# Wide attention scores on four quarters of TensorE, the bias product behind the second k and first v, and the grouped k's lower half spread by GpSimd

**Trace summary.** How to read it: one execution, slowest core, us unless ns; L and a number is a source line. 1 busy time by engine, 2 the same in 40 slices (tenths; PEclk the granted TensorE clock), 3 DMA queues, 4 the chain that set the end, 5 groups by cost and what they waited for, 6 DMA issues and landing times.

```text
span 745.0 us, 19122 instructions
## 1 busy us (share of the span) xinstructions
PE 712.2 (96%) x5733; PEld 564.4 (76%) x5733; DVE 554.1 (74%) x2563; ACT 614.6 (82%) x2547; POOL 359.8 (48%) x436
## 2 busy tenths in 40 slices
PE   7989999999999999999999999999999999899996
PEld 6767877777777787877777786778787777677774
DVE  6466676676766766667898988898989898667673
ACT  4897887877988877778899999999999999677782
POOL 5563543433555433344456676847565555333331
PEclk8999999999999999999999999999999999999999
DMA  6394665555667555554677798868777777655543
GB/s 221 96 271 156 191 192 171 177 174 166 207 216 227 169 168 172 162 164 148 209 231 235 219 281 235 258 215 249 227 234 230 234 233 227 193 164 176 161 152 113
DMA packets 182774, 147.60 MB, mean 198 GB/s; under 512 B 13616, under 2 KB 145808, under 8 KB 182672
## 3 DMA queue, kind: packets, MB, share of 16 engines
q1 hardware_dynamic: 182016, 146.33, 63.6%
q10 hardware_dynamic: 656, 0.06, 0.1%
HBM read 79.22 MB, written 67.11 MB: 196 GB/s over the span
## 4 chain that ended last, share of the span: by engine, by line
PE 67%; DVE 15%; issue 8%; ACT 3%; POOL 3%; DMA 2%; SPq 1%; ACTq 0%; POOLq 0%
PE ps_p L531 12%; PE ps_p L533 11%; PE ps_p L532 11%; PE ps_o L680 10%; PE ps_s L639 10%; PE ps_y L531 4%; DVE probs L1031 4%; DVE ps_s L1014 3%; PE ps_y L533 2%; PE ps_y L532 2%; ACT probs L854 2%; DVE o_hl L1042 2%; PE ps_s L650 2%; DVE nmax L1014 2%; PE ps_o L687 2%
## 5 line engine op out<-in xcount | busy, mean ns | idle before, releaser
L854 ACT ACTIVATE probs<-ps_s,nmax 128x128 f32<-128x128 f32 x1024 | 366.8, 387 | 97.9 <-DVE nmax L1014 92.9
L480 POOL TENSOR_TENSOR probs<-probs,rden 128x512 f32<-128x512 f32 x252 | 262.7, 1043 | 351.9 <-DVE rden L1025 350.4
L1014 DVE CUSTOM_DVE_ANT_0 ps_s<-ps_s,bias 128x128 f32<-128x128 f32 x768 | 200.0, 324 | 114.1 <-issue 114.1
L854 ACT ACTIVATION_READ_ACCUMULATOR probs<-ps_s,nmax 128x1 f32 x1024 | 230.7, 225 | 0.0
L1031 DVE STREAM_TRANSPOSE probs<-probs 128x512 f32<-128x512 f32 x252 | 174.9, 694 | 3.4 <-POOL probs L480 3.2
L639 PEld LDWEIGHTS ps_s<-k_sb,q_sb 64*128 64x128 f32 x1536 | 93.2, 187 | 33.9 <-ACT probs L854 23.5
L680 PE MATMUL ps_o<-probsT,v_sb 128*64 128x128 f32 x1504 | 102.8, 279 | 12.9 <-DMA probsT<-blocks 7.3
L639 PE MATMUL ps_s<-k_sb,q_sb 64*128 64x128 f32 x1536 | 111.6, 285 | 1.7 <-ACT probs L854 1.2
L1014 DVE DVE_READ_ACCUMULATOR2_ANT nmax<- 128x1 f32 x768 | 110.5, 144 | 0.0
L680 PEld LDWEIGHTS ps_o<-probsT,v_sb 128*64 128x64 f32 x1504 | 80.5, 136 | 30.3 <-issue 14.8
L1042 DVE TENSOR_TENSOR o_hl<-ps_o,o_hl 128x512 fp32r<-128x512 f32 x94 | 64.7, 688 | 23.9 <-ACT o_hl L828 23.4
(11 more groups left out here) (126 smaller groups left out, 1106.1 us busy)
## 6 DMA issues: line engine op xcount, KB each, us to landing
blocks<-probs SPq DMA_DIRECT2D x252, 256.0 KB, 2.5
probsT<-blocks SPq DMA_DIRECT2D x504, 128.0 KB, 2.8
raw<-in_raws SPq DMA_DIRECT2D x28, 256.0 KB, 3.9
raw<-in_raws SPq DMA_DIRECT2D x24, 192.0 KB, 3.1
xT<-in_x SPq DMA_DIRECT2D x4, 256.0 KB, 4.6
out_x<-xT SPq DMA_DIRECT2D x4, 256.0 KB, 3.5
v_sb<-in_rows ACTq DMA_DIRECT2D x1, 49.5 KB, 3.1
tok_i<-in_tokens ACTq DMA_DIRECT2D x1, 1.5 KB, 2.6
```

The source lines that it names most:

```text
L480: pool.tensor_tensor(p, p, rden[:, n % 4, :].unsqueeze(1).unsqueeze(3).to_broadcast([P, NB32, 4, BL]), ALU.mult).then_inc(norm_done, 1)
L854: last = act.activation(dst, src, ACT.Exp, scale=scale, bias=nmax[:, n % 4, j:j + 1], accum_out=den[:, n % 4, j:j + 1])
L1014: last = dve.tensor_tensor_reduce(sc, sc, bias[:, layer, :], 1.0, FAR, ALU.add, ALU.min, nmax[:, n % 4, j:j + 1])
```

**Starting point.**

- time, median of 3 runs: 747.03 us (746.17 to 749.65)
- the profiled execution: its time, its span: 746.86 us, 745.0 us
- busy in the span: PE, PEld, DVE, ACT, POOL: 712.2, 564.4, 554.1, 614.6, 359.8 us
- granted TensorE clock, mean: 0.993

**Computes.**

```python
def wide(x, ctx, mask_A, mask_B, Wq, Wk, Wv, Wo, bo, tokens_A, tokens_B):
    q, k, v = x @ Wq, ctx @ Wk, ctx @ Wv            # split into 16 heads of 64
    logits = einsum('bhqd,bhkd->bhqk', q, k) * 64 ** -0.5
    col_bias = zeros((128, 128))                    # two products of a mask and a column choice
    col_bias = col_bias.at[:, tokens_A].set((-20 * (1 - mask_A))[:, None])
    col_bias = col_bias.at[:, tokens_B].set((-20 * (1 - mask_B))[:, None])
    probs = softmax(logits + col_bias)
    return einsum('bhqk,bhkd->bhqd', probs, v) @ Wo + bo + x

def narrow(x, cond, wq, wk, wv, wo, norm_w):
    xn = rmsnorm(x, norm_w)
    q, k, v = xn @ wq, cond @ wk, cond @ wv         # q: 4 groups x 4 heads of 8; k, v: 4 heads of 8
    attn = softmax(einsum('btgrd,bsgd->bgrts', q, k) * 8 ** -0.5)
    return x + einsum('bgrts,bsgd->btgrd', attn, v) @ wo
```

**Patch.** The scores of a wide head and sample, before one matmul of 64 rows x 128 columns of weights, become two of 64 x 64. The bias product is issued behind the pieces of slot 0 (the second k and the first v) instead of ahead of them. VectorE writes the lower half of the narrow k in one operation to a new buffer `nk_lo`, and GpSimd multiplies it by four columns of 0 and 1 flags into the four copies; the copies are no longer cleared at the start.

```diff
         bias = sb("bias", [P, WIDE, T])
         bo_sb = sb("bo_sb", [P, WIDE])
         nw_sb = sb("nw_sb", [P, 1])
-        flags_sb = sb("flags_sb", [P, 2])
+        flags_sb = sb("flags_sb", [P, 2 + KV])
 
 
         nw_hl = sb("nw_hl", [P, 2, 8, P], F32R)
         nk = sb("nk", [P, 2, KV, NT], F32R)
         nq = sb("nq", [P, REP, NT], F32R)
         nh = sb("nh", [P, 512], F32R)
+        nk_lo = sb("nk_lo", [P, NT], F32R)
 
 
         nv = sb("nv", [P, NB, KV, 2 * VPAD + RD])
@@ -298,6 +299,7 @@
         written, crossed = [sem(f"written{i}") for i in range(PR // 2)], [sem(f"crossed{i}") for i in range(PTR // 2)]
         o_ready, o_hi, o_lo = sem("o_ready"), sem("o_hi"), sem("o_lo")
         no_hi, no_lo = sem("no_hi"), sem("no_lo")
+        nk_ready = sem("nk_ready")
         made, nh_hi, used = sem("made"), sem("nh_hi"), [sem(f"used{i}") for i in range(PRING)]
         y_ready, x_done = sem("y_ready"), sem("x_done")
         xs_hi, xs_lo = sem("xs_hi"), sem("xs_lo")
@@ -461,7 +463,6 @@
             pool.iota(iota_i[:, :], pattern=[[1, T]], base=0, channel_multiplier=0).then_inc(ident_ready, 1)
             pool.wait_ge(ident_ready, 2)
             pool.memset(ones[:, :], 1.0).then_inc(ident_ready, 1)
-            pool.memset(nk[:, :, :, :].bitcast(F32), 0.0).then_inc(cleared, 1)
             pool.memset(nv[:, :, :, :], 0.0).then_inc(cleared, 1)
 
             def lower(j):
@@ -511,10 +512,25 @@
                 pool.tensor_tensor(no_hl[:, 1, :], no_sum[:, :], no_hl[:, 0, :].bitcast(F32), ALU.subtract)\
                     .then_inc(no_lo, 1)
 
+            def nk_spread(ng):
+
+                wait_used(pool, "nk", ng)
+                if ng > 1:
+                    pool.wait_ge(scores_ready, AT["n", ng - 2, REP - 1, 1] + 1)
+                elif ng == 0:
+                    pool.wait_ge(columns_loaded, 16 * 3)
+                shape = [P, KV, NT]
+                pool.tensor_tensor(nk[:, ng % 2, :, :], nk_lo[:, :].bitcast(F32).unsqueeze(1).to_broadcast(shape),
+                                   flags_sb[:, 2:2 + KV].unsqueeze(2).to_broadcast(shape), ALU.mult)\
+                    .then_inc(nk_ready, 1)
+
             for n in range(FIRST - 5, LAST):
                 for j in range(len(RAW)):
                     if RAW[j][0] == n and on_pool(j):
                         lower(j)
+                for piece in PIECES.get(n - 2, ()):
+                    if piece[0] == "nk":
+                        nk_spread(piece[1])
                 if n in NSUM:
                     n_lower(NSUM[n])
                 if n in NSQ:
@@ -627,17 +643,28 @@
                 three(bank_of("ny", ng)[:, 0:NT], (nw_hl[:, 0, 7, :], nw_hl[:, 1, 7, :]),
                       (no_hl[:, 0, :], no_hl[:, 1, :]), True, True).then_inc(made, 1)
 
-            def wide_scores(n):
-
+            def wait_scorable(n):
                 _, ws, p, _ = SLOTS[n]
                 wait(pe, exp_done, n + 2 - SRING)
                 wait_used(pe, "k", ws, p)
                 wait_used(pe, "q", ws, p)
+
+            def score(n, h, b, c, keys=T):
+
+                p = SLOTS[n][2]
+                part, at = slice(h * HD, (h + 1) * HD), b * T + c * HD
+                return pe.matmul(ps_s[(n + h) % SRING][c * HD:(c + 1) * HD, b * T:b * T + keys],
+                                 q_sb[part, p % 2, at:at + HD], k_sb[part, p % 2, b * T:b * T + keys], start=True,
+                                 stop=True)
+
+            def wide_scores(n):
+
+
+                wait_scorable(n)
                 for b in range(GB):
                     for h in range(2):
-                        part = slice(h * HD, (h + 1) * HD)
-                        mm = pe.matmul(ps_s[(n + h) % SRING][:, tok(b)], q_sb[part, p % 2, tok(b)],
-                                       k_sb[part, p % 2, tok(b)], start=True, stop=True)
+                        for c in range(2):
+                            mm = score(n, h, b, c)
                         if b == GB - 1:
                             mm.then_inc(scores_ready, 1)
 
@@ -645,7 +672,7 @@
                 _, ng, r, b = SLOTS[n]
                 wait(pe, exp_done, n + 1 - SRING)
                 if b == 0:
-                    wait_used(pe, "nk", ng)
+                    pe.wait_ge(nk_ready, ng + 1)
                     wait_used(pe, "nq", ng, r // 2)
                 pe.matmul(ps_s[n % SRING][:, :].rearrange("p (h t) -> p h t", h=KV), nq[:, r, tok(b)],
                           nk[:, ng % 2, :, tok(b)], start=True, stop=True).then_inc(scores_ready, 1)
@@ -697,14 +724,8 @@
             for n in range(FIRST, LAST):
                 if n == 0:
                     wide_scores(0)
-                    pe.wait_ge(ident_ready, 3)
-                    pe.wait_ge(rows_ready, WIDE)
-                    pe.matmul(ps_y[:, 0:WIDE * T], alpha[:, :], sel[:, :, :].rearrange("p l t -> p (l t)"), start=True,
-                              stop=True).then_inc(bias_made, 1)
                 if 0 <= n < NS:
                     if SLOTS[n][0] == "n":
-                        if SLOTS[n][1:] == (0, 0, 0):
-                            pe.wait_ge(cleared, 1)
                         narrow_scores(n)
                     elif SLOTS[n][3] == 0 and n:
                         wide_scores(n)
@@ -740,6 +761,11 @@
                         t_piece(*of)
                     else:
                         ny_piece(*of)
+                if n == 0:
+                    pe.wait_ge(ident_ready, 3)
+                    pe.wait_ge(rows_ready, WIDE)
+                    pe.matmul(ps_y[:, 0:WIDE * T], alpha[:, :], sel[:, :, :].rearrange("p l t -> p (l t)"), start=True,
+                              stop=True).then_inc(bias_made, 1)
 
         @block.scalar
         def _(act):
@@ -817,7 +843,7 @@
                 if ng:
                     act.wait_ge(o_ready, O_NTH["n", ng - 1, REP - 1] + 1)
                 else:
-                    act.wait_ge(cleared, 2)
+                    act.wait_ge(cleared, 1)
                 sign_used(act.activation(nv[:, :, :, VPAD:VPAD + RD], bank_of("nv", ng)[:, 0:NB * KV * RD]
                                          .rearrange("p (b h d) -> p b h d", b=NB, h=KV), ACT.Copy), "nv", ng)
 
@@ -957,13 +983,9 @@
 
             def nk_lower(ng):
                 dve.wait_ge(nh_hi, NH_NTH["nk", ng] + 1)
-                if ng > 1:
-                    dve.wait_ge(scores_ready, AT["n", ng - 2, REP - 1, 1] + 1)
-                for h in range(KV):
-                    part = slice(32 * h, 32 * h + 32)
-                    last = dve.tensor_tensor(nk[part, ng % 2, h, :], bank_of("nk", ng)[part, 0:NT],
-                                             nh[part, 0:NT].bitcast(F32), ALU.subtract)
-                sign_used(last, "nk", ng)
+                wait(dve, nk_ready, ng)
+                sign_used(dve.tensor_tensor(nk_lo[:, :], bank_of("nk", ng)[:, 0:NT], nh[:, 0:NT].bitcast(F32),
+                                            ALU.subtract), "nk", ng)
 
             def nq_lower(ng, i):
                 dve.wait_ge(nh_hi, NH_NTH["nq", ng, i] + 1)
@@ -1131,10 +1153,11 @@
             out[:, :, RD * i:RD * i + RD] = w.reshape(w.shape[0], KV, RD)
         return out.reshape(w.shape[0], P)
 
-    flags = _np.zeros((P, 2), a["x"].dtype)
+    flags = _np.zeros((P, 2 + KV), a["x"].dtype)
     for p in range(P):
         flags[p, 0] = RD ** -0.5 if p % 32 // RD >= 2 else 0.0
         flags[p, 1] = p % 32 // RD % 2
+        flags[p, 2 + p // 32] = 1.0
     wk, wq, wv, wo = (stacked(name) for name in ("Wk", "Wq", "Wv", "Wo"))
     nwq = a["L2_xattn_wq"].reshape(C, KV, REP, RD)
     ctx = a["ctx_2048"].reshape(B * T, KT, P).transpose(2, 1, 0)
```

**Forecast.** TensorE was taken as the limit from 100 to 200 us, and TensorE, ScalarE and VectorE together from 400 to 600 us. From 747 us, 5 for scores, 3 for the start and 1 for grouped k gave 738 us, range 729 to 749.

**Outcome.** Faster: a run takes 1.7% less time than it did.

| | before | changed |
|---|---|---|
| time, median of 4 runs | 746.60 us (745.85 to 749.65) | 735.06 us (732.80 to 736.12) |
| the profiled execution: time, span | 746.86 us, 745.0 us | 732.80 us, 730.9 us |
| matmul records, PE busy | 5733, 712.2 us | 7269, 703.5 us |

The ratio is 0.9834, 95% interval 0.9804 to 0.9863: 12.4 us faster by the ratio (0.0166 x 746.6), with 10 to 15 us in the interval. Times of one kernel scatter by several us with the granted clock of the execution; what that does to the comparison is worked out behind the experiments.

What follows compares the result with a forecast made beforehand.

Steps and rivals of the forecast that it cites:

- The limit: From 100 to 200 us TensorE alone is full, so shorter score groups help; from 400 to 600 us three engines share it.
- The quarters: Wide scores: 32 records on four quarters take 1.06 us instead of 1.16 us; 0.05 us taken 96 times, 5 us gained.
- The narrow k: Grouped k: VectorE's four operations become one, TensorE's 2.8 us wait goes, GpSimd gets about 2.1 us; net gain 1 us.
- The start: After the first scores, 12 matmuls, about 5 us, move into 3.4 us of TensorE idle time; 3 us counted as gain.
- The way to slower: Score groups: issuing twice the loads and matmuls holds a quarter's record to 0.034 us, the group to 1.33 us; 759 us.

**Why the prediction was right, and where it was not.**

The change made the kernel 12.4 us faster (ratio 0.9834, 0.9804 to 0.9863; 735.06 us), where 738 us was forecast. It has two main causes of about equal size, each measured alone against the kernel before: the rework of the narrow layer's k, 6.9 us (0.9882 to 0.9934), and the scores on quarters, 5.4 us (0.9904 to 0.9952). The bias product's new place alone gave 0.7 us, not distinguishable from none. Their sum, 13.0 us, is that of the whole change within its interval. Part of it is the granted clock: against runs of the kernel before at the same mean clock, the change is worth 9.5 us, the narrow k 5.7, the quarters 5.4 and the bias product's place -0.7; the other 3 us go with a mean clock of 0.995 against 0.991, and whether the change brought that clock or the executions had it by luck is open.

- **The limit.** The prediction said that TensorE alone is full from 100 to 200 us, so that a shorter score group shortens the run there. It does: with the quarters alone the kernel gained 0.060 us a group between the 10th and 45th of 96 groups. In the stretch with the narrow slots it said three engines share the limit, and there the quarters alone gained 1.5 us in 32 groups where the same slope gives 1.9, of which up to 0.8 us may be a shift that a kernel with unchanged groups shows too. The forecast took the gain 96 times all the same, and that held within this uncertainty.
- **The quarters, 5 us forecast, 5.4 us measured.** The size was right, the reason for it only partly. The forecast put the gain into each record, 0.025 us on a quarter by the narrow weighing against 0.058 us on a half. With the same scores done twice over, the second time cost 0.89 us on halves and 0.87 us on quarters, so streaming is nearly equal and some 0.04 of the 0.06 us come once a group, at its edges. What is smaller at the edge is the weight load: a mean of 132 ns with 64 columns, 187 ns with 128. The Trainium skill ("TensorE: Matmul & The Clock Gate", LDWEIGHTS (loading the stationary operand)) says that a weight load's time goes with the columns and not with the rows; the trace agrees, since a load of 128 rows x 64 columns takes 136 ns here and one of 64 x 64 takes 132. Whether the load makes the 0.04 us or something else at the edges was not tried.
- **The narrow k, 1 us forecast, 6.9 us measured: the step that failed.** The forecast named both effects, four VectorE operations of 0.42 us that become one and a TensorE wait behind them that goes, and then netted them down to 1 us against GpSimd's new operation; it gave no working for the net. Against an equal clock the part is worth 5.7 us. Three things were missed. The bank was released 1.3 us sooner eight times, and that took away not only TensorE's 3.8 us of waiting (the forecast read 2.8, one of two groups of rows) but also 4.3 us in which ScalarE, 92% busy from 330 to 630 us (275.83 of 300), waited to write the next operand's upper half. With VectorE's load kept as before (the spread done there) and only the release earlier, the kernel gained 4.8 us; with the load taken from VectorE as well, 6.9 us (the intervals overlap; in the traces it is 3.4 us against 5.3 us over the narrow stretch, and at an equal clock 2.7 against 5.7 us). So some 0.5 to 0.7 of the gain comes from the release; how TensorE's and ScalarE's waits share in that was not separated. And the price set against it did not come: GpSimd's operation took 1.90 us (2.1 was assumed), and VectorE's wait for GpSimd's normalised rows went from 3.2 us to 2.4 us, not up. GpSimd waited 116 us of the 300 us there before and still 101 us after, in 86 waits for VectorE's reciprocals, so the new operation filled idle time.
- **The start, 3 us of 5 forecast, 0.7 us measured (0.9969 to 1.0013): this step failed too.** The forecast said that the idle time ahead of the bias product would take the 12 matmuls, and it did. Its 5 us were 12 matmuls at 0.43 us, the lower clock level; in the idle time they went at 0.23 us, 2.8 us in all. It did not see that the three banks into which projections are written were then full: behind the bias product and six more matmuls the next one waited 2.56 us for ScalarE, which emptied the bank only behind the first exponentials. With ScalarE emptying the banks first, that wait was gone, the second score group started 3.75 us sooner (20.08 us against 23.83 us), and the kernel took 731.95 us, 3.1 us less than the changed one (2.7 us at an equal clock). The 3 us were there, behind one more wait. Some 1.4 us of the 3.75 are the clock: behind the wait the changed kernel's matmuls went at 0.43 us instead of 0.23.
- **The way to slower.** Twice the loads and matmuls might have held a quarter's record to 0.034 us, a price that no run shows. The group of 32 records takes 1.10 us, as against 1.33 us in that case: issuing did not limit it.

That 738 us came close to 735 us is luck in two of three terms: 2 us too much for the start and 6 us too little for the narrow k (4 and 5 us at an equal clock), which partly cancel.

**What to carry to other kernels.**

When an operation both holds a buffer and loads an engine, price the buffer as well as the load, and look for every engine that waits for its release: here two engines did, and the sooner release alone was worth about half of the gain or more. When work goes to an engine that has idle time ahead of each of its operations, look for a consumer's wait that would grow before netting a price against it; here none did. Work moved into idle time needs free output banks; look for who empties them, and behind what. Compare times at the same granted clock where it is on record: here it moved the time of one and the same kernel by some 7 us, more than each part of the change.

**What the runs showed of the hardware.**

- Scores of 64 x 128 x 128 on halves and on quarters stream at nearly the same rate, 0.89 and 0.87 us for eight head-samples, but a group on quarters costs 0.04 us less at its edges (1.09 - 0.89 = 0.20 us against 1.04 - 0.87 = 0.17 us, before rounding). Sixty-four records (32 of loads, 32 of matmuls) pass in 1.04 us without a sign that issuing them limits.
- One 128 x 1024 float32 multiplication with two broadcast operands took 1.90 us on GpSimd and 1.23 us on VectorE. GpSimd's row:

```profile
L523 POOL TENSOR_TENSOR nk<-nk_lo,flags_sb x8: 1898/1899/1905, 331.3 to 585.5; 128x1024 fp32r<-128x1024 f32 x8
```

- The granted clock near the start differs from one execution to the next: from 15 to 25 us it was 0.68 before, 0.83 in the changed kernel and 1.00 with the bias product moved alone. A matmul of 128 x 512 took 0.43 us at the lower level (0.50, 1.2 GHz) and 0.23 us at the higher (1.00, 2.4 GHz), start to start. Between the last two kernels, with the same wait of 2.5 us for a bank, one fell to the lower level and one did not. Their second score groups start 2.5 us apart (23.83 and 21.31 us): 1.1 us because the bank came free sooner (20.13 and 19.03 us), the other 1.4 us by the clock. So a gain of some microseconds at the start should not be judged from one trace.
- The mean granted clock of an execution tells its time: over 23 runs of the kernel before it went from 0.986 to 0.997 and the time from 751.1 to 742.4 us, 0.67 us per 0.001.
